# Expert feed-forward kernel: gathered token rows turned by transposing DMA transfers from SyncE's queue in place of TensorE transposes and a VectorE copy

## The diff under test

SyncE's queue, idle in the second part before, gets a loop over the 64 steps with two transposing transfers in each: one takes the 128 gathered rows of one half (128 x 512 fp16, 128 KB) from `xs[s]` and writes them as four turned 128x128 blocks into `xhl[s]`. Each waits for its gather and, from the third step on, for the last W1 product that read `xhl[s]`. TensorE's transposes and VectorE's copy of 128x1024 fp16 are gone, with their two semaphores; TensorE waits for the transfers (`x_turned`) ahead of each W1 product. VectorE's pick of the scores now waits for the gathers directly, and GpSimd's gather into `xs[s]` also waits for the transposing transfers that read the buffer.

```diff
--- before.py
+++ after.py
@@ block.sync
+            for k in range(NT):
+                s = k % 2
+                for u in range(SUB):
+                    sp.wait_ge(row_gathered[s][u], 16 * (k // 2) + 16)
+                    if k >= 2:
+
+                        sp.wait_ge(S["mm1_done"], 4 * k - 4)
+                    sp.dma_start_transpose(xhl[s].rearrange("p (b u r) -> p b u r", b=4, u=SUB)[:, :, u, :],
+                                           xs[s][:, ROW * u:ROW * u + 2 * D]).then_inc(x_turned[s], 16)
@@ block.gpsimd, gather(k)
                     pool.wait_ge(S["slot_free"], k - 1)
+                    pool.wait_ge(x_turned[k % 2], 32 * (k // 2))
                     pool.sem_inc(S["pool_tick"], 1)
@@ block.vector
-            def split_x(k, s, free):
-                dve.wait_ge(S["xt_done"], k + 1)
+            def pick_cw(k, s, gathered_):
                 for u in range(SUB):
-                    if free is not None and u == 0:
-
-                        dve.wait_ge(S["slot_free"], k - 1)
+                    dve.wait_ge(row_gathered[s][u], gathered_)
                     last = v.scalar_tensor_tensor(out=junk8[s][:, E * u:E * (u + 1)], in0=iota_sb[:, :],
...
                 last.then_inc(S["slot_free"], 1)
-                if free is not None:
-                    dve.wait_ge(S["mm1_done"], free)
-                v.tensor_copy(xhl[s], PS16[:, 1024 * s:1024 * (s + 1)]).then_inc(S["x_split"], 1)
...
-            def step(k, s, first):
-                split_x(k + 2, s, 4 * k + 4)
+            def step(k, s, half, first):
+                pick_cw(k + 2, s, 16 * half + 32)
                 split_h(k + 1, 1 - s, None if first and s == 0 else k)
                 scale_y(k, s, None if first else 16 * k - 16)
@@ block.tensor
-            def turn_x(k, s, gathered_, free):
-                for u in range(SUB):
-                    pe.wait_ge(row_gathered[s][u], gathered_)
-                if free is not None:
-                    pe.wait_ge(S["x_split"], free)
-                for u in range(SUB):
-                    for w in range(2):
-                        for c in range(2):
-                            o = 1024 * s + 512 * w + 2 * P * c + P * u
-                            last = t.transpose(PS16[:, o:o + P], xs[s][:, ROW * u + 256 * w + P * c:ROW * u + 256 * w + P * (c + 1)],
-                                               ident16[:, :])
-                last.then_inc(S["xt_done"], 1)
-
-            def w1_product(k, s, e, first):
-                pe.wait_ge(S["x_split"], k + 1)
+            def w1_product(k, s, e, turned, first):
+                pe.wait_ge(x_turned[s], turned)
...
-            turn_x(0, 0, 16, None)
-            turn_x(1, 1, 16, None)
-            w1_product(0, 0, experts_of(0, 1)[0], True)
+            w1_product(0, 0, experts_of(0, 1)[0], 32, True)
...
             def step(k, s, half, e0, e1, first):
-                w1_product(k + 1, 1 - s, e1, False)
-                turn_x(k + 2, s, 16 * half + 32, k + 1)
+                w1_product(k + 1, 1 - s, e1, 32 * half + 32 * (1 + s), False)
                 w2_product(k, s, e0, None if first else k - 1)
```

More of the change, by code:

```diff
@@ L278, in build @@
             w_hi w_scaled w_free_pool w_free_dve
-            b2_loaded y_biased xt_done x_split gelu_done mm1_done h_hi h_split mm2_done y_done
+            b2_loaded y_biased gelu_done mm1_done h_hi h_split mm2_done y_done
             slot_free dve_tick pool_tick vart_ready rstdt_ready varp_ready rstdp_ready
@@ L289, in build @@
         row_gathered = [[sem(f"row_gathered{s}{u}") for u in range(SUB)] for s in range(2)]
+        x_turned = [sem(f"x_turned{s}") for s in range(2)]
         added = [sem(f"added{u}") for u in range(SUB)]
@@ L1086, in _ @@
             dve.wait_ge(S["b2_loaded"], 16)
-            split_x(0, 0, None)
-            split_x(1, 1, None)
+            pick_cw(0, 0, 16)
+            pick_cw(1, 1, 16)
             split_h(0, 0, None)
-            def step(k, s, first):
-                split_x(k + 2, s, 4 * k + 4)
+            def step(k, s, half, first):
+                pick_cw(k + 2, s, 16 * half + 32)
                 split_h(k + 1, 1 - s, None if first and s == 0 else k)
                 scale_y(k, s, None if first else 16 * k - 16)
-            step(0, 0, True)
-            step(1, 1, True)
+            step(0, 0, 0, True)
+            step(1, 1, 0, True)
             with dve.Fori(1, NT // 2 - 1) as i:
-                step(2 * i, 0, False)
-                step(2 * i + 1, 1, False)
+                step(2 * i, 0, i, False)
+                step(2 * i + 1, 1, i, False)
             split_h(NT - 1, 1, NT - 2)
@@ L1314, in _ @@
             ex = experts_of(NT - 2, 2)
-            w1_product(NT - 1, 1, ex[1], False)
+            w1_product(NT - 1, 1, ex[1], 16 * NT, False)
             w2_product(NT - 2, 0, ex[0], NT - 3)
```

## What the kernel has to compute

```
h = tokens(x, x_txt)                      # (64, 114, 256): patch embeddings and text embeddings
h = h + s4(layernorm(h))                  # state-space convolution
flat_x = layernorm(h).reshape(-1, 256)    # 7296 tokens
gate = softmax(flat_x @ w_gate.T)         # 8 experts
topk_scores, topk_idx = top_k(gate, 2)
h1 = gelu(einsum('td,edh->teh', flat_x, W1) + b1)      # 256 -> 1024
y = einsum('teh,ehd->ted', h1, W2) + b2                # 1024 -> 256
out = h + einsum('ted,te->td', y, cw)     # cw: the two scores of each token, 0 elsewhere
```

## The kernel as it stood

| | |
|---|---|
| measured time, median of 3 | 1146.69 us (1146.5 to 1146.72) |
| the profiled execution's own time | 1146.85 us |
| its span | 1145.0 us |
| TensorE matmul busy | 939.3 us (82%) |
| TensorE weight load busy | 806.4 us (70%) |
| VectorE busy | 742.4 us (65%) |
| GpSimd busy | 523.6 us (46%) |
| ScalarE busy | 373.4 us (33%) |
| share of TensorE in the chain that ended last | 65% |
| mean granted TensorE clock over the span | 0.9 of full speed |

### Its profile

The page is one execution under the profiler, slowest core; times in us unless marked ns, Lnnn a source line. Parts: engine busy times, 40 slices in busy tenths (PEclk is TensorE's granted clock), DMA queues, the critical chain, the costliest instruction groups (busy, mean ns, idle before and its releaser), DMA issues.

```text
span 1145.0 us, 28409 instructions
## 1 busy us (share of the span) xinstructions
PE 939.3 (82%) x8869; PEld 806.4 (70%) x8870; DVE 742.4 (65%) x1942; ACT 373.4 (33%) x702; POOL 523.6 (46%) x412
## 2 busy tenths in 40 slices
PE   5887849816412269999999999999999999999995
PEld 4654539715301158888888888888888888888884
DVE  8917985898599955656565656556565656556562
ACT  1013428836742122232323232232323232232321
POOL 5682534425560034545455454545445454545443
PEclk9998988855555579999999999999999999999998
DMA  6750064374372212323232232323232332323222
GB/s 182 189 128 1 1 137 157 113 270 134 120 209 93 74 38 39 51 42 56 40 53 43 50 46 47 51 42 56 41 52 42 52 46 47 51 42 56 38 46 28
DMA packets 59017, 86.04 MB, mean 75 GB/s; under 512 B 14586, under 2 KB 46721, under 8 KB 58593
## 3 DMA queue, kind: packets, MB, share of 16 engines
q0 software_dynamic: 26448, 39.21, 20.7%
q1 hardware_dynamic: 8828, 30.70, 8.7%
q10 hardware_dynamic: 23704, 15.65, 4.6%
HBM read 48.86 MB, written 32.49 MB: 71 GB/s over the span
## 4 chain that ended last, share of the span: by engine, by line
PE 65%; DVE 19%; DMA 5%; issue 4%; POOL 4%; ACT 1%; DVEq 1%; SPq 0%; POOLq 0%; ACTq 0%
PE PS L1273 10%; PE PS L1274 10%; PE PS L1275 10%; PE PS L1290 10%; PE PS L1288 10%; PE PS L1289 10%; DMA arena<-in_table,idx 4%; PE PS L1254 3%; PE PS L1194 2%; DVE arena L896 2%; DVE arena L995 2%; DVE arena L994 2%; DVE arena L855 2%; DVE stats L790 1%; POOL arena L369 1%
## 5 line engine op out<-in xcount | busy, mean ns | idle before, releaser
L631 ACT ACTIVATE arena<-PS,b_sb 128x256 f32<-128x256 f32 x512 | 214.8, 471 | 488.7 <-PE PS L1275 488.0
L464 POOL DMA_INDIRECT out_rows<-arena,sid x128 | 204.5, 1598 | 339.4 <-DVE arena L1083 298.1
L1273 PE MATMUL PS<-arena 128*128 128x256 f16 x1024 | 280.1, 273 | 11.8 <-issue 11.7
L1275 PE MATMUL PS<-arena 128*128 128x256 f16 x1024 | 279.8, 273 | 0.0
L1274 PE MATMUL PS<-arena 128*128 128x256 f16 x1024 | 279.8, 273 | 0.0
L1290 PE MATMUL PS<-arena 128*128 x1024 | 279.1, 273 | 0.0
L1288 PE MATMUL PS<-arena 128*128 x1024 | 279.1, 273 | 0.0
L1289 PE MATMUL PS<-arena 128*128 x1024 | 279.1, 273 | 0.0
L450 POOL DMA_INDIRECT arena<-rows,sid x128 | 149.9, 1171 | 106.2 <-DVEq L1034 66.1
L1062 DVE TENSOR_TENSOR arena<-arena 128x512 f16<-128x512 f32 x256 | 178.8, 698 | 8.8
L1046 DVE SCALAR_TENSOR_TENSOR junk<-iota_sb,t_exp,arena 128x8 f32<-128x8 f32 x128 | 24.9, 226 | 229.2 <-PE PS L1254 229.2
(11 more groups left out here) (213 smaller groups left out, 1162.1 us busy)
## 6 DMA issues: line engine op xcount, KB each, us to landing
ring_arena<-in_wts SPq DMA_DIRECT2D x32, 512.0 KB, 3.8
out_rows<-arena ACTq DMA_DIRECT2D x1, 7296.0 KB, 25.4
ring_arena<-in_xP SPq DMA_DIRECT2D x18, 384.0 KB, 4.0
arena<-arena SPq DMA_DIRECT2D x4, 1024.0 KB, 13.5
rows<-arena ACTq DMA_DIRECT2D x1, 3840.0 KB, 17.2
rows<-arena ACTq DMA_DIRECT2D x1, 2304.0 KB, 10.2
arena<-rows,sid POOLq DMA_INDIRECT x128, 2.9
out_rows<-arena,sid POOLq DMA_INDIRECT x128, 3.8
```

What stands on the lines that cost most here:

```text
L464: pool.indirect_dma_start(out, bass.IndirectOffsetOnAxis(ap=sid[:, c:c + 1], axis=0), ys[k % 2][:, D * u:D * (u + 1)], None, compute_op=AL ...
L631: nc.scalar.activation(hg[q][:, 256 * c:256 * (c + 1)], bank(2 + q, 256, 256 * c), ACT.Gelu, bias=b1_sb[:, bass.ds(e * FCH + (2 * q + c), 1)],
L1273: t.matmul(dst, hi, xhi[s][:, 256 * c:256 * (c + 1)], start=c == 0, stop=False)
L1275: last = t.matmul(dst, lo, xhi[s][:, 256 * c:256 * (c + 1)], start=False, stop=c == 1)
```

## Measured

The kernel now needs 2.5% less time.

The changed kernel takes 1117.09 us (median of 4, 1116.8 to 1118.35), the kernel before 1146.6 us beside it: a ratio of 0.9745, 95% interval 0.9729 to 0.9762, so 29.5 us less. The profiled execution's span is 1115.5 us against 1145.0.

What follows compares the result with a forecast made beforehand. The prediction took TensorE to bound the expert loop, busy 98.39 of 100 us. Its terms, -28.8 + 2 plus 1 us for contention, made about -26 us, so 1121 us, with a range of 1115 to 1140.

Steps and rivals of the forecast that it cites:

- The term for the transposes: Expert loop on TensorE: eight transposes, 0.45 us of each 10.93 us step, leave the path; 28.8 us less over 64 steps.
- VectorE's copy: Expert loop: removing the copy is worth nothing by itself, as VectorE is busy 58.50 of 100 us and not waited for.
- The transfers stay hidden: Each step: two transfers, 2 to 5 us each estimated, fit at 5.2 us apiece; about 15.7 us covers their latency.
- The start of the loop: Between first gather and first product: first transfers stand open, about 3 us, less 1 us for transposes there; +2 us.
- The term for contention: Expert loop: transposing transfers contend with gathers and adding transfers, adding 1 us.
- The way to the other side: Expert loop: a transfer takes 6.4 us, twice the plain one; steps last 12.8 us, kernel about 1266 us; slower: chance 0.23.

## Review

### Why the prediction was right, and which of its terms were off

**The main cause.** The kernel gained 29.5 us (1146.6 to 1117.09 us) because TensorE alone sets the pace of the expert loop, and the change takes eight transposes, 0.45 us, out of each of its steps. With those transposes put back on TensorE, their results unused and the transposing transfers kept, the kernel took 1148.85 us, a ratio of 1.001 (0.9997 to 1.0024) to the kernel before; from the first W1 product to the last matmul it took 716.9 us, where the kernel before takes 716.8 and the changed one 689.3. An instruction in the order of an engine that never idles costs its time, whether or not a later product needs its result.

**The term for the transposes was right but counted two groups too many.** The prediction took 64 groups of 0.45 us, 28.8 us, off the path. Two of the 64 stood ahead of the first product, in the wait at the start of the loop; 62 stood behind it, 27.9 us, and the trace shows 716.8 - 689.3 = 27.5 us from the first W1 product to the last matmul. The prediction also read a step as 10.93 us; over all 64 it was 716.8/64 = 11.2 us, because every second step has a gap of 0.44 us where the loop goes round.

**VectorE's copy was worth nothing, as predicted.** With a copy of the same size put back, VectorE was busy 29 us longer and the kernel took 1118.5 us; the stretch from the first W1 product to the last matmul stayed at 688.9 us.

**The transfers stay hidden, as predicted, but the tests for it were the wrong ones.** The prediction asked that each of a step's two transfers take at most 5.2 us if they run one after the other, with an estimate of 2 to 5 us for one, and it gave their latency 15.7 us, from the time the buffer for the turned rows is free to the product that reads it. Measured, one takes 2.4 us from the start of its issue to landing, of which the issue holds SyncE 1.19 us, and the next is issued meanwhile. And what opens a transfer is not the free buffer but the gather, which lands some 5.7 us later (612.3 against about 606.6 us in one step), since it is issued behind the adding transfers of the step four before. The chain that counts runs from that step's W2 product over scaling, adding transfers, gathers and transposing transfers to the W1 product: it takes 14.5 us where TensorE has about 21 us of work, so about 6 us were to spare. With the transfers left out and SyncE passing the signal on, they give back 0.4 us in all steps together (688.9 against 689.3 us from the first W1 product to the last matmul). Made twice, the kernel took 1120.4 us, and that stretch was 1.2 us longer, all of it before the first added transfer and at a lower granted clock (0.57 against 0.77 over the first 7 us). Made four times, the chain reached 24.4 us and the kernel took 1198.8 us, with SyncE's queue still waiting 85.4 us for gathers; its eight issues a step took 10.5 of 10.8 us, and 9.2 us of the chain's 24.4 are such issues.

The Trainium skill, DMA: Bandwidth & Descriptors, section "Anatomy of one DMA — SWDGE (gpsimd) path", fits transfers issued from GpSimd by 2.0 us and the bytes over 436 GB/s; for 128 KB that is an estimated 2.3 us, near the measured 2.4 us. It puts most of the 2 us down to the wait for completion and not to setup. Here SyncE's issue alone holds 1.19 of the 2.4 us, and no run splits the rest.

**The start of the loop was overpriced.** The prediction put +2 us there. From the slots being known to the first W1 product it took 8.97 us before and 9.07 us after, so +0.1 us. The transfers do cost 3.6 us there (5.5 us without them), but the order before held a cost of its own: TensorE turned two steps ahead of the first product, so it waited for the gathers of both, and now it waits for those of one. That the two nearly cancel was not foreseen.

**The term for contention was not there.** The prediction put +1 us for gathers and adding transfers slowed by the transposing ones. The DMA engines' share rose from 0.29 to 0.43, but gathers landed in 2.8 us (2.9 before). Adding transfers landed in 4.1 us (3.8 before), and in 4.1 us as well with the transposing ones left out. The 0.4 us above are the most that the steps can have lost by it.

**The rest, and the luck in it.** The sum was -26 us, the measured difference -29.5: 1.3 us of transposes less than thought, 1.9 us at the start and 1 us of contention that did not come, and 1.9 us ahead of the loop, in code that the change leaves alone. So two errors of opposite sign hid each other in part. The last 1.9 us are scatter as far as the runs tell: in the traces of six other kernels that part ended between 403.3 and 408.4 us, and the interval of the ratio covers a gain of 27 to 31 us.

**The way to the other side** was a transfer at 6.4 us, with 1266 us. It failed at its first step: the transfer that turns 128 KB does not land later than a plain store of the same size (2.4 against 3.2 us, both from the start of the issue). Even twice the transfers did not bring it about. Its price was also too high for its own premise: against a mean step of 11.2 us, steps of 12.8 us add about 102 us, not 120.

### What to carry to other kernels

Where one engine is dense, count what stands in its order behind the first wait and multiply: a group of eight transposes, 0.45 us in each of 62 steps, was 2.4% of this kernel, and moving it to an idle queue gave back 27.5 of 27.9 us. Test whether moved work stays hidden by the whole chain that it joins (here 14.5 of 21 us), and not by its rate or its engine's share alone; four times the transfers still just fitted the rate (10.5 of 10.8 us a step) and cost 82 us. Where TensorE had two waits in place of one behind the loop's branch, each round took a tenth of a microsecond more. And before a microsecond is put down to a change, compare the granted clock at the start of the stretch: one kernel here lost 1.2 us by it before its change had begun to act.

### What the runs showed of the hardware

- A transposing transfer of 128x512 fp16 within SBUF keeps SyncE's queue 1.19 us and lands 2.4 us after its issue began. From 440 to 1080 us its queue's packets are these, 65280 for 120 issues, 544 a transfer, about 241 bytes each:

```profile
q1 hardware_dynamic: 65280, 15.74, 12.4%
```

  12.4% of 640 us over 120 transfers is 0.66 us of all 16 engines each, or 198 GB/s by packet time. The Trainium skill, DMA: Bandwidth & Descriptors, section "Latency and other measured facts", has 261 GB/s as the effective bandwidth of a transposing transfer with a non-contiguous middle dimension, measured on one kernel; the 198 GB/s here are below that.
- GpSimd's issue of an adding transfer grew from 1599 to 1759 ns in the changed kernel. It is not the transposing transfers: with them left out it was 1771 ns, and with them kept but TensorE's transposes put back 1600 ns. What makes the difference was not tried; it is off the path.
- With every transfer made four times, a wait of TensorE of about 3 us was followed by 4.1 us at a granted clock of 0.60, most of it at the lower of the two levels (1.2 of 2.4 GHz). Over the whole loop this made about 14 of the 82 us.
